# Deltas of two blocks on ScalarE and GpSimd, a late second delta in the first block, and retuned slot tables in a one-core Mamba, attention and FFN kernel

### What does this kernel compute?

```python
x = L0_attn_x                                            # [4, 512, 128]
x = x + attention_block(mamba_block(_layernorm(x)))      # first Mamba, attention, SiLU-gated FFN
x = x + ternary_ffn(_layernorm(x))                       # weights rounded to -1, 0, 1
x = x + second_mamba(_layernorm(x))
x = x + top1_of_8_experts(x)

def mamba_block(x, ...):
    residual = x
    x_ssm, z = jnp.split(rmsnorm(x) @ in_proj_w.T, 2, axis=-1)
    x_ssm = silu(conv1d(x_ssm))                          # 4 taps, causal, per channel
    ssm_p = x_ssm @ x_proj_w.T                           # B, C and dt_raw
    delta = softplus(dt_raw @ dt_w.T + dt_b)
    h = exp(delta*A) * h + delta * B * x_ssm             # over time, 16 states, 256 channels
    y = sum_n(h * C) + x_ssm * D_skip
    return residual + (y * silu(z)) @ out_proj_w.T
```

### What does the change do?

It has four parts, shown in the diff.

1. `MOVED_DELTA = (1, 2)`: in blocks 1 and 2 VectorE's `delta_of` is left out. ScalarE writes `Relu` of the dt bank to `delta` ahead of its Abs, and GpSimd adds `spt` to it, right ahead of `du`. `MOVED_GATE` is empty, so the code added for it gives no instruction.
2. In block 0 the second half's delta stands at slot 39 in place of 35, the fold and the scaling of the norm one slot later, the first SiLU copy of z at slot 39 in place of 36.
3. The norms of sequences 1, 2 and 3 start at slots 4, 26 and 32 in place of 2, 14 and 26; 32 is slot 0 of block 1.
4. The tables have new numbers, and a head may reach 12 slots into its own block in place of 8 (`HEAD_ENDS`).

```diff
-NSTART = {1: 2, 2: 14, 3: 26}
-LATE_AT = 15
-Z_FIRST = (36, 39)
-N_SCALED = 3
+NSTART = {1: 4, 2: 26, 3: 32}
+LATE_AT = 14
+Z_FIRST = (39, 39)
+N_SCALED = 4
+FOLD_AT = 4
+HEAD_ENDS = 12
...
+MOVED_DELTA = (1, 2)
+MOVED_GATE = ()
...
-A_START = ((8, 11, 16, 19, 22, 25), (6, 14, 18, 20, 23, 27), (5, 10, 14, 18, 23, 25), (6, 11, 15, 18, 21, 25))
+A_START = ((7, 11, 16, 19, 22, 28), (6, 14, 18, 20, 23, 27), (6, 10, 13, 18, 21, 25), (6, 11, 15, 18, 21, 25))
...
                 for h in range(HALVES):
+                    if c in MOVED_DELTA and t == at[f"du{h}"]:
+                        pool.wait_ge(sems["softplus"], 3 * (2 * c + h + 1))
+                        pool.tensor_tensor(delta[:, h], delta[:, h], spt[:], ALU.add).then_inc(sems["delta"], 1)
                     if t == at[f"du{h}"]:
                         pool.wait_ge(sems["delta"], 2 * c + h + 1)
...
+                if c in MOVED_DELTA:
+                    act.wait_ge(sems["dA"], 2 * (STEPS * (c - 1) + PAIRS * (h + 1)))
+                    if n >= 4:
+                        act.wait_ge(sems["du"], n - 3)
+                    else:
+                        act.wait_ge(sems["dub"], 1)
+                    act.activation(delta[:, h], bank[:, HB, :], ACT.Relu)
                 act.activation(spt[:], bank[:, HB, :], ACT.Abs).then_inc(sems["softplus"], 1)
...
                     for k, at in NSTART.items():
-                        if b == 0:
-                            norm_ahead(k, t - at)
+                        norm_ahead(k, 32 * b + t - at)
                     visits(b, t)
-                    if t < 8:
+                    if t < HEAD_ENDS:
                         head(b, t + 32)
...
-                    if t == head_at(c)[f"delta{h}"]:
+                    if t == head_at(c)[f"delta{h}"] and c not in MOVED_DELTA:
                         delta_of(c, h)
...
-                    if b == 0 and t == 3:
+                    if b == 0 and t == FOLD_AT:
```

More of the change, by code:

```diff
@@ L313, in dbu_upto, with ycp_upto @@
             return g - sum(1 for q in TURNED_STEPS if q < g)
+        def ycp_upto(n):
+            return n + sum(1 for k in range(n - 1) if k // 2 in MOVED_GATE)
         def mamba_of(c):
@@ L496, in weights, with tail @@
                                        ALU.mult).then_inc(sems["conv_w"], 1)
+            def tail(c, h, t):
+                if c in MOVED_GATE and t == TAIL[c][f"gate{h}"]:
+                    pool.wait_ge(sems["ycp"], ycp_upto(2 * c + h + 1) + 1)
+                    pool.wait_ge(sems["zs"], c + 1)
+                    pool.tensor_tensor(zs[:, c % 2, h], ht[:], zs[:, c % 2, h], ALU.mult).then_inc(sems["gate"], 1)
             def beside(b, t):
+                if b >= 1:
+                    tail(b - 1, 0, t + 32)
+                    tail(b - 1, 1, t)
                 if b < BLOCKS:
+                    tail(b, 0, t)
                     weights(b, t)
                     for k, at in NSTART.items():
-                        if b == 0 and t == at + NAT["xn"]:
+                        if 32 * b + t == at + NAT["xn"]:
                             n_input(k)
-                    if t < 8:
+                    if t < HEAD_ENDS:
                         head(b, t + 32)
@@ L678, in y_copy @@
                 if c + h >= 1:
-                    act.wait_ge(sems["back"], 2 * c + h)
+                    act.wait_ge(sems["gate" if (2 * c + h - 1) // 2 in MOVED_GATE else "back"], 2 * c + h)
                 if c >= SEQS - 1 and h == 0 and c + 1 < BLOCKS:
@@ L686, in tail @@
                     y_copy(c, h)
+                if c in MOVED_GATE and t == TAIL[c][f"gate{h}"]:
+                    act.wait_ge(sems["back"], 2 * c + h + 1)
+                    act.activation(ht[:], bank[:, HB, :], ACT.Copy).then_inc(sems["ycp"], 1)
             def head(c, t):
@@ L695, in head @@
                         act.activation(xn1[:], bank[:, HB, :], ACT.Copy).then_inc(sems["l_cp"], 1)
-                        act.wait_ge(sems["back"], 2 * (c - 1))
+                        act.wait_ge(sems["gate" if c - 2 in MOVED_GATE else "back"], 2 * (c - 1))
                         act.activation(ht[:], bank[:, HB, :], ACT.Square).then_inc(sems["l_cp"], 1)
@@ L1133, in tail @@
             def tail(c, h, t):
-                if t == TAIL[c][f"gate{h}"] and (c, h) != (LAST_BLOCK, 1):
+                if t == TAIL[c][f"gate{h}"] and c not in MOVED_GATE and (c, h) != (LAST_BLOCK, 1):
                     gated(c, h)
```

82 lines of the change are left out of this document (41 added, 41 removed).

### Where does the old version spend its time?

The page is one execution under the profiler, slowest core; times in us unless marked ns, Lnnn a source line. Parts: engine busy times, 40 slices in busy tenths (PEclk is TensorE's granted clock), DMA queues, the critical chain, the costliest instruction groups (busy, mean ns, idle before and its releaser), DMA issues. The chain is left out here.

```text
span 734.6 us, 9893 instructions
## 1 busy us (share of the span) xinstructions
PE 598.2 (81%) x3364; PEld 396.8 (54%) x3364; DVE 587.7 (80%) x592; ACT 495.6 (67%) x921; POOL 420.2 (57%) x234
## 2 busy tenths in 40 slices
PE   7686686878978879998699996898587588869995
PEld 3253454456544546544555555454454467659995
DVE  3789999998989769888697889788899899754442
ACT  4769733877598777888878788677957688303221
POOL 0269753465565465725565347675686587345663
PEclk9699889798999889999899997899899899969998
DMA  5850740084006600009300084004700833066661
GB/s 134 315 184 15 283 178 1 0 292 185 29 0 229 248 0 1 1 4 330 143 1 0 1 300 176 1 0 143 319 1 1 306 156 98 22 201 230 215 196 47
DMA packets 35660, 91.63 MB, mean 125 GB/s; under 512 B 7491, under 2 KB 13114, under 8 KB 35610
## 3 DMA queue, kind: packets, MB, share of 16 engines
q1 hardware_dynamic: 34138, 87.93, 34.1%
q0 software_dynamic: 1472, 3.06, 1.6%
HBM read 87.87 MB, written 3.11 MB: 124 GB/s over the span
## 5 line engine op out<-in xcount | busy, mean ns | idle before, releaser
L529 POOL TENSOR_TENSOR hc<-hst,bc 128x1024 f32<-128x1024 f32 x127 | 299.0, 2362 | 166.5 <-DVE hst L1101 79.0
L1113 DVE TENSOR_TENSOR_SCAN hst<-dA,bank 128x1024 f32<-128x1024 f32 x84 | 191.4, 2282 | 2.1 <-PE bank L1765 0.2
L673 ACT ACTIVATE dA<-delta,m_A_s 128x511 f32<-128x511 f32 x256 | 173.2, 712 | 9.1 <-DVE hst L1113 6.0
L1475 PE MATMUL bank<-ident,hc 128*128 128x128 f32 x1016 | 142.8, 288 | 12.5 <-POOL hc L529 12.5
L1475 PEld LDWEIGHTS bank<-ident,hc 128*128 128x128 f32 x1016 | 125.3, 151 | 42.6 <-issue 24.0
L1084 DVE TENSOR_TENSOR bank<-bank,bc 128x1024 f32<-128x1024 f32 x79 | 97.1, 1229 | 10.0 <-DMA bc<-crows 3.7
L1382 PE MATMUL bank<-arena 128*32 128x128 f32 (+6 forms) x466 | 52.9, 362 | 11.6 <-ACT arena L763 6.5
L469 POOL TENSOR_TENSOR du<-delta,xs 128x512 f32<-128x512 f32 x15 | 19.1, 1271 | 66.5 <-DVE delta L1125 66.5
L1101 DVE TENSOR_TENSOR_SCAN hst<-dA,bank 128x512 f32<-128x512 f32 x44 | 53.7, 1220 | 1.5
L1095 DVE TENSOR_TENSOR_SCAN hst<-dA,bank 128x512 f32<-128x512 f32 x44 | 53.5, 1215 | 0.8
L1382 PE MATMUL bank<-ht,bc 128*128 128x128 f32 x368 | 47.4, 284 | 0.5 <-ACT ht L982 0.5
(11 more groups left out here) (262 smaller groups left out, 1093.9 us busy)
## 6 DMA issues: line engine op xcount, KB each, us to landing
bc<-crows SPq DMA_DIRECT2D x126, 512.0 KB, 9.2
bc<-in_w SPq DMA_DIRECT2D x23, 512.0 KB, 3.7
xin<-in_xT SPq DMA_DIRECT2D x8, 256.0 KB, 4.3
rows_out<-arena SPq DMA_DIRECT2D x1, 1056.0 KB, 5.7
conv<-in_m_cw SPq DMA_DIRECT2D x2, 512.0 KB, 3.9
crows<-prow SPq DMA_DIRECT2D x8, 64.0 KB, 1.6
arena<-rows_out,source POOLq DMA_INDIRECT x23, 3.9
out_rows<-zs,target POOLq DMA_INDIRECT x23, 2.5
```

What stands on the lines that cost most here:

```text
L529: pool.tensor_tensor(hc[:, g % HCRING], hst[:, g % HRING], bc[:, p, 1], ALU.mult) \
L673: act.activation(dA[:, g % RING, j, 1:], delta[:, h, 1:], ACT.Exp, scale=M[mamba_of(c)]["A"][:, h, n:n + 1]).then_inc(sems["dA"], 1)
L1113: dve.tensor_tensor_scan(hst[:, g % HRING].rearrange(flat), dA[:, g % RING].rearrange(flat), bank[:, first_bank:first_bank + 2, :].rearran ...
L1475: last = pe.matmul(bank[:, YB, P * j:P * j + P], hc[:, g % HCRING, n, P * j:P * j + P], ident[:], start=False, stop=s % PAIRS == PAIRS - 1 ...
```

### How long did it take before?

| | |
|---|---|
| median of 3 runs | 737.82 us (737.41 to 739.19) |
| the profiled execution | 736.42 us, of which the span of the trace is 734.6 us |
| busy in the span | PE 598.2 (81%), DVE 587.7 (80%), ACT 495.6 (67%), POOL 420.2 us (57%) |
| instructions | 9893 |
| bytes moved | 91.63 MB, mean 125 GB/s |

### What did the forecast say?

It took VectorE's chain of drive and scan to bound the steps, with PE and ACT sharing the pace in block 3. Terms 0 - 3.5 - 1.9 - 1.5 = -6.9 us from 737.82 gave 730.9, range 724.2 to 739.0.

### What happened to the run time?

New time over old: 0.9842, so faster.

The changed kernel takes 723.39 us (median of 4 runs, 721.42 to 726.23), the kernel before 737.62 in the same comparison. The ratio is 0.9842, 95% interval 0.9802 to 0.9881, so 8.8 to 14.6 us faster, 11.7 by the ratio. The forecast was -6.9 us, some six tenths of that.

What follows compares the result with a forecast made beforehand.

Steps and rivals of the forecast that it cites:

- (a): Block 0's start: 0 us, since time won before the drive's wait for spread rows only lengthens that wait.
- (b): Block 0 into block 1: -3.5 us, from waits and deltas leaving VectorE, less 1.0 given back.
- (c): Block 1 into block 2: -1.9 us, 3.13 won by the same edit less 1.2 given back.
- The three waits and two deltas: Block 0 into block 1 on VectorE: waits of 1.16, 0.82 and 1.34 and two deltas of 0.61 go, 4.54 us.
- the gate's wait of 0.9: First gate into block 1, now ahead of scan 15: waits about 0.9 us for its turn back, bank ready at 84.2.
- rival 1: Block 3 swallows the 5 us won earlier, VectorE waiting there for PE and ACT: 736 to 738 us, chance 0.15.
- its 2.3 us of loss: Four deltas moved to GpSimd in blocks 1 and 2: 2.3 us more engine time by the rule, not charged.
- (d): New tables in blocks 2 to 7: -1.5 us, half of the 3.03 wait; bounds -6 and +4.
- the gate of 357.25: Block 3 into block 4: gate waiting 3.03 us moves three slots; most comes back at the residual already waiting 1.49.
- The last score group (2): Early block 2: sequence 0's last score group collides, (c) becomes about +3.5 us, total 736.3, chance 0.08.
- The copy of y behind the GELU (3): Passages with an FFN: ScalarE's y copies fall behind a GELU in two more, +12.2 us, 743.1, chance 0.10.
- More from the tables (4): Blocks 2 to 7: (d) at its bound, sum nearer -13 us, time 722 to 727, chance 0.07.

Runs made afterwards that it cites:

- experiment 4: Changed kernel with block 0's edits undone (second delta, fold, norm scaling, z copy, norm starts, decay-factor copy): 728.54 us, 0.9902 to the kernel before.
- experiment 1: Changed kernel with later tails, heads, attention and FFN tables as before; moved deltas, norms and blocks 0 to 2 stay changed: 735.38 us, 1.0001 to the kernel before.
- experiment 9: The changed kernel run once more with no edit: 722.85 us, 0.9855 to the kernel before.
- experiment 11: Changed kernel with block 3's tail edited: second-half y copy at slot 2 not 3, gate at 5 not 7: 725.57 us, 0.9882 to the kernel before.
- experiment 12: As experiment 11, plus block 0's scaling of the decay factors one slot later, as before the change: 726.86 us, 0.9881 to the kernel before.
- experiment 3: Changed kernel with the four deltas of blocks 1 and 2 back on VectorE at their old slots: 722.91 us, 0.9822 to the kernel before.
- experiment 2: Kernel before with only the later tables new (tails of blocks 2 to 7, heads of 3 to 7, attention and FFN): 723.59 us, 0.9837 to the kernel before.
- experiment 5: Kernel before with only the streams new (attention tables of sequences 1 to 3, and FFN tables): 733.70 us, 0.9982 to the kernel before.
- experiment 6: Kernel before with only the tails of blocks 2 to 7 new: 737.58 us, 1.0022 to the kernel before.
- experiment 8: Kernel before with tails of blocks 2 to 7 and heads of blocks 3 to 7 new, streams as before: 736.66 us, 0.9990 to the kernel before.
- experiment 10: Kernel before with streams and tails of blocks 2 to 7 new, heads as before: 735.62 us, 1.0001 to the kernel before.

### Why was the prediction half right?

**(a), 0 in the first block:** right, with the mechanism. Step 8 starts 0.37 us earlier than before, and the drive's wait for spread rows took the rest (1.44 to 2.26). The term left out the other edits to block 0, which experiment 4 puts at about 5 us with the new head.

**(b) and (c), -5.4 at the two passages:** the mechanism was right in part, and its reach was not. The three waits and two deltas are gone from the earlier trace rows, and step 19 starts 1.0 to 2.9 us earlier in the profiled executions that have blocks 0 and 1 of the changed kernel (the changed kernel and experiments 1, 9, 11 and 12, the last with the scaling one slot later), against a forecast of 3.5. Step 35 starts 2.2 to 5.9 earlier, but 0.1 to 3.1 in executions whose lists there are those of before. Scan 16 was to start 2.0 earlier and starts at 89.22, before at 89.17. Two things I had not priced or had wrong: the scaling of the decay factors, held in the changed order, made VectorE come 1.8 later at scan 9, so the gate's wait of 0.9 did not show; and that wait was sized too small. In experiment 12, where the scaling is free, it is 2.26, and scan 16 starts at 89.53, no earlier either. TensorE's row there shows the add ending the chain, as the sum had it:

```profile
84.58 0.63 PE L1525 MATMUL bank<-ident,ht 128*128 128x128 f32 x4 [0.23 <-POOL delta L468]
```

The hc ahead of that add ended at 83.2 and not at 81.84, so the bank is ready at 85.2 and not at 84.2. At the end, experiment 1 finds between -1.9 and +2.0 us for all of this part, and experiment 3 finds no difference without the move. It is not rival 1 as it was stated: in the profiled execution of experiment 1 block 5 starts 6.2 us earlier than in the one of before, so block 3 did not swallow it there. Where it goes is not shown. The rule of the Trainium skill, GPSIMD Engine Reference, § 4.1 Engine selection, against elementwise work on GpSimd agrees with the add's 1.26 us against 0.69 on VectorE, but whether its 2.3 us of loss came can't be told: experiment 3's interval is wider than that.

**(d), -1.5 for the later tables:** this is the step that failed, by its size. By experiment 2 it is -12.0 (737.62 x 0.0163; -8.3 to -15.7), twice the lower bound of -6. I priced the tables wait by wait: which entry moves, which wait stands there, what it can save. Of VectorE's waits at the gates, 9.1 us in seven, I listed only 1.34 and 3.03; all but 1.0 of them went. For one table at a time the small price agrees with the runs: the passage alone (0.9991), the tails alone (1.0022), the streams alone (0.9982) each stay within 0.25% of no change, and at the gate of 357.25 most did come back at the residual. What it could not show is that tails, heads and streams together give what no subset gives. The interplay is shown as a fact by experiments 2, 5, 6, 8 and 10, and in part by place (the table above). Why two of the three are worth nothing in the median is not settled. That the time fell into the range at all is luck: -5.4 that came to about nothing and -1.5 that came to -12.0 are two errors of opposite sign.

**Rivals.** The last score group (2) didn't collide: the maximum at 175.10 waits 0.84 and not 4. The copy of y behind the GELU (3) stayed where it was, and experiment 11 moved its idle time of 5.88 on TensorE without removing it. More from the tables (4), which had 0.07, is what came.

A smaller part of the gain goes with TensorE's clock, below.

### What carries over to other kernels?

When lists of several engines are retuned together, the price of an entry read from the trace of before holds for that entry alone; a joint change must be bounded by the waits of the whole stretch (here 74 us of VectorE idle), not by the sum of single waits. Work taken off the busiest engine is worth nothing when the next wait on that engine ends at the same time whatever it does, as at the drive of 41.91 and at the gate of experiment 12; find that wait first. And run the parts and their pairs before giving the credit to the part that the change is named after.

### What did the runs show of the hardware?

**The granted clock of TensorE and the spread of runs.** Runs of one and the same kernel spread by 0.4% to 2.0%, and the mean granted clock goes with it: over all runs of the kernels here (193, each against the mean of its kernel on its chip) 0.01 less clock goes with 4.5 us more, correlation -0.71. The changed kernel's ten runs have a mean clock of 0.923, those of before 0.918, so some 2 of the 12 us go with the clock, if it is cause and not companion. One pair of executions of the same program shows what a late rise goes with. The window of 90 to 96 us and 96 to 102, first in the changed kernel:

```profile
90.00:96.00 6.00, 3.72 (x11) 2.34 (x12) 5.86 (x5) 2.93 (x6) 5.92 (x5) 0.72 1.03 411
96.00:102.00 6.00, 6.00 (x37) 4.39 (x38) 6.00 (x7) 5.90 (x10) 5.92 (x4) 1.00 0.91 365
```

then in its second profiled execution, experiment 9:

```profile
90.00:96.00 6.00, 3.92 (x11) 2.38 (x12) 5.86 (x5) 2.74 (x6) 5.92 (x4) 0.50 1.03 408
96.00:102.00 6.00, 6.00 (x26) 5.04 (x27) 3.76 (x4) 5.90 (x10) 5.92 (x5) 0.65 0.60 240
```

Ahead of it TensorE stood idle for 2.91 us in the one and 3.29 in the other. In the one the clock is back at its upper level (2.4 GHz) before 96 us, in the other it stays at the lower (1.2 GHz) for some 4 us more (a mean of 0.65 over 6 us), TensorE gets through 26 matmuls in the second window where the other has 37, and VectorE, busy all the time in the one, stands idle for 2.24 us in the other; TensorE is late with the projection, and the residual waits:

```profile
102.15 0.69 DVE L1171 TENSOR_TENSOR x<-bank,x 128x512 f32<-128x512 f32 x1 [1.65 <-PE bank L1412]
```

From step 20 on all scans of that execution start 2 us later, and from step 48 to 80 both need the same time to 0.03 us. So 4 us more at the lower clock went with 2 us on a chain that VectorE sets over most of the steps. Why the clock rose late in the one is not shown: from 84 to 90 us it was already lower there (a mean of 0.78 against 1.00), so the idle time ahead is not the only difference.

**A copy of 32 elements for 2.4 us.** VectorE's scaling of a 128x32 tile (32 numbers on each of 128 partitions) took 2.36 us beside an hc on GpSimd and 0.15 without one. The hc beside it, in the changed kernel:

```profile
61.25 2.34 POOL L550 TENSOR_TENSOR hc<-hst,bc 128x1024 f32<-128x1024 f32 x1 [1.59 <-PE bank L1505]
```

The copy starts at 61.27 and ends with that hc, to 0.04 us. In experiment 9 it starts 1.10 us into an hc and takes 1.29, again to the hc's end. It is the same hold as in the earlier trace rows for a tile 16 times as large: what is paid in these rows is the rest of GpSimd's instruction and not a share of the copy's own length. The Trainium skill, GPSIMD Engine Reference, § 1 Specifications, has GpSimd's SBUF interfaces shared with VectorE and names contention with VectorE's instructions in a two-port mode or with two SBUF inputs. The rows agree that the two engines hold each other up; in which mode VectorE ran, no run here shows.
